# Splitting two GpSimd blocks of a planned transformer layer into two items each

### Which function is being tuned?

```python
def attn(x, ...):                                  # x is the normalised input
    Q, K, V = heads(x @ Wq + bq), heads(x @ Wk + bk), heads(x @ Wv + bv)
    logits = einsum('bqhd,bkhd->bhqk', Q, K) * scale
    attn = softmax(where(causal, logits, -inf))
    h = layernorm(x @ dp_w1 + dp_b1) * ln_g + ln_b
    drift = (gelu(h) @ dp_w2 + dp_b2)[..., 0]
    gate = tanh(gelu(drift[..., None] * g_w1[0] + g_b1) @ g_w2 + g_b2)[..., 0]
    out = einsum('bhqk,bkhd->bqhd', attn * gate[:, None, None, :], V)
    return out @ Wo + bo

x = x + attn(layernorm(x))
x = x + moe(layernorm(x))       # top 2 of 8 experts by group, and a shared expert
```

### What does the change do?

Two kinds of GpSimd item become two items each. The output projection's item `CP` keeps the product; the bias addition becomes an item `CQ` behind it. The item `VA`, which built the values of a group's four heads, becomes two items of two heads, and the semaphore that tells of built values is raised by the second. The scheduler's durations are 1330 and 1330 ns in place of 2600, and 730 and 730 in place of 1500. The projection's matmuls `CW` still follow `CP`, which is now the product alone; the residual `CX` and the next quarter's load `CO` follow `CQ`. The instructions on data, their operands and their counts are the same.

```diff
-                    add("PE", ("AV", n, t), 1380, due_v, [("WL", 0), ("AC", n, t), ("VA", n - 1, GROUPS - 1)], 1, FULL)
+                    add("PE", ("AV", n, t), 1380, due_v, [("WL", 0), ("AC", n, t), ("VA", n - 1, GROUPS - 1, PAIRS - 1)], 1, FULL)
...
     def values(n, g):
-        add("POOL", ("VA", n, g), 1500, at(n, g) - 4000, [("PK", K_HALVES), ("GL", n), ("PV", n - 1, g, NSTEP - 1)])
+        for p in range(PAIRS):
+            add("POOL", ("VA", n, g, p), 730, at(n, g) - 4000, [("PK", K_HALVES), ("GL", n), ("PV", n - 1, g, NSTEP - 1)])
...
-        add("PE", ("PV", n, g, s), 100 * len(kts) + round(cols * 4 / 2.4), due + 4000, ready + [("VA", n, g)],
+        add("PE", ("PV", n, g, s), 100 * len(kts) + round(cols * 4 / 2.4), due + 4000, ready + [("VA", n, g, PAIRS - 1)],
...
-        add("SP", ("CO", n, q), 5 * ISSUE, pre, [("CV", n, c), ("CW",) + prev + (QT - 1,), ("CP",) + prev, ("SR",) + back],
+        add("SP", ("CO", n, q), 5 * ISSUE, pre, [("CV", n, c), ("CW",) + prev + (QT - 1,), ("CQ",) + prev, ("SR",) + back],
             lands=4500)
-        add("POOL", ("CP", n, q), 2600, pre + 4000, [("CO", n, q)])
+        add("POOL", ("CP", n, q), 1330, pre + 4000, [("CO", n, q)])
+        add("POOL", ("CQ", n, q), 1330, pre + 4000, [("CP", n, q)])
         for i in range(QT):
             add("PE", ("CW", n, q, i), 950, pre + 7000, [("CP", n, q)], 1, FULL)
-            add("DVE", ("CX", n, q, i), 430, pre + 7000, [("CW", n, q, i)], frees=(("CW", n, q, i), None))
+            add("DVE", ("CX", n, q, i), 430, pre + 7000, [("CW", n, q, i), ("CQ", n, q)], frees=(("CW", n, q, i), None))
...
-            def build_values(item, n, g):
-                if n == 0 and g == 0:
+            def build_values(item, n, g, p):
+                if n == 0 and g == 0 and p == 0:
                     pool.wait_ge(ones_set, K_HALVES + 1)
...
-                if n:
+                if n and p == 0:
                     pool.wait_ge(pv_done, ((n - 1) * GROUPS + g + 1) * NSTEP)
-                for h in range(GROUP):
+                for h in range(2 * p, 2 * p + 2):
...
-                last.then_inc(va_built, 1)
+                if p == PAIRS - 1:
+                    last.then_inc(va_built, 1)
...
                 nc.gpsimd.tensor_tensor(oc[:], oc[:], lb[:], ALU.mult).then_inc(c_norm, 1)
+
+            def add_bias(item, n, q):
+                buf = q % 2
                 nc.gpsimd.tensor_tensor(x1[:, buf, :, :], x1[:, buf, :, :],
                                         bo[:].unsqueeze(1).to_broadcast([P, QT, E]), ALU.add).then_inc(c_norm, 1)
```

More of the change, by code:

```diff
@@ L361, in gate @@
         add("DVE", ("GK", n), 300, due, [("GJ", n)])
-        add("ACT", ("GL", n), 300, due, [("GK", n), ("VA", n - 1, GROUPS - 1)])
+        add("ACT", ("GL", n), 300, due, [("GK", n), ("VA", n - 1, GROUPS - 1, PAIRS - 1)])
     def values(n, g):
-        add("POOL", ("VA", n, g), 1500, at(n, g) - 4000, [("PK", K_HALVES), ("GL", n), ("PV", n - 1, g, NSTEP - 1)])
+        for p in range(PAIRS):
+            add("POOL", ("VA", n, g, p), 730, at(n, g) - 4000, [("PK", K_HALVES), ("GL", n), ("PV", n - 1, g, NSTEP - 1)])
     def maxima(n, g):
@@ L1199, in _ @@
                                     "GH": gate_hidden, "GJ": gate_dot2, "VA": build_values, "MK": mask,
-                                    "CP": normalise, "CK": rstd_c, "SX": scatter_tile, "GY": gather_tile,
+                                    "CP": normalise, "CQ": add_bias, "CK": rstd_c, "SX": scatter_tile, "GY": gather_tile,
                                     "CB": mix_one, "CC": mix_two,
```

### What did one profiled run look like?

How to read it: one execution, slowest core, us unless ns; L and a number is a source line. 1 busy time by engine, 2 the same in 40 slices (tenths; PEclk the granted TensorE clock), 3 DMA queues, 4 the chain that set the end, 5 groups by cost and what they waited for, 6 DMA issues and landing times.

```text
span 1822.4 us, 34371 instructions
## 1 busy us (share of the span) xinstructions
PE 1647.6 (90%) x12720; PEld 984.7 (54%) x12720; DVE 1299.1 (71%) x2528; ACT 1082.9 (59%) x1808; POOL 782.3 (43%) x1198
## 2 busy tenths in 40 slices
PE   7789889988997999899997999899998999979888
PEld 4344445434644566455654556555664557646677
DVE  4767767876796778786786767878687666944666
ACT  2556755575556655675547665586556765547432
POOL 4425522452236221632227861453218772247850
PEclk9799999999999999999998999999999999989999
DMA  4566655544346433543544764644535764336530
GB/s 150 163 178 193 173 159 165 168 134 114 105 121 175 138 114 103 161 127 107 153 122 135 213 190 133 180 112 113 167 90 164 217 184 140 85 102 209 156 107 13
DMA packets 192707, 261.24 MB, mean 143 GB/s; under 512 B 19616, under 2 KB 127264, under 8 KB 192544
## 3 DMA queue, kind: packets, MB, share of 16 engines
q1 hardware_dynamic: 181792, 229.67, 43.7%
q0 software_dynamic: 10752, 29.37, 5.5%
HBM read 130.98 MB, written 127.40 MB: 142 GB/s over the span
## 4 chain that ended last, share of the span: by engine, by line
PE 44%; DVE 13%; DMA 13%; POOL 12%; ACT 7%; issue 6%; SPq 5%; another core or an unknown queue 1%; POOLq 0%; DVEq 0%; ACTq 0%
PE ps_all L2026 9%; PE ps_all L1916 7%; DVE mx L1505 6%; PE ps_all L1864 5%; PE ps_all L1896 4%; PE ps_all L2057 4%; ACT probs L1314 4%; DMA qk_s<-ql 4%; POOL xs_s L1163 3%; PE ps_all L1848 3%; PE ps_all L1925 2%; PE ps_all L1834 2%; POOL yab L1175 2%; DMA yab<-ys_s,slot_u 2%; DMA x<-in_x 1%
## 5 line engine op out<-in xcount | busy, mean ns | idle before, releaser
L1505 DVE TENSOR_REDUCE mx<-ps_all 128x2 f32<-128x1024 f32 (+2 forms) x640 | 617.8, 1006 | 135.1 <-PE ps_all L1871 74.1
L1314 ACT ACTIVATE probs<-ps_all 128x1024 f32<-128x1024 f32 x576 | 572.1, 1027 | 197.2 <-PE ps_all L1896 185.4
L1131 POOL TENSOR_SCALAR_AFFINE_SELECT probs<-probs 128x512 f32<-128x512 f32 x256 | 161.3, 644 | 483.1 <-ACT probs L1314 481.9
L1864 PE MATMUL ps_all<-k_st,q_st 63*128 63x512 f32 (+3 forms) x1536 | 301.5, 427 | 57.0 <-ACT probs L1314 24.0
L1916 PE MATMUL ps_all<-probs,vaug 128*32 128x512 f32 (+3 forms) x3072 | 319.9, 516 | 31.2 <-POOL probs L1131 18.5
L1896 PE MATMUL ps_all<-q_st,k_st 64*128 64x512 f32 (+3 forms) x1536 | 260.6, 398 | 25.9 <-DVE mx L1505 11.3
L1864 PEld LDWEIGHTS ps_all<-k_st,q_st 63*128 63x128 f32 x1536 | 151.6, 194 | 178.2 <-ACT probs L1314 63.2
L1896 PEld LDWEIGHTS ps_all<-q_st,k_st 64*128 64x128 f32 x1536 | 129.3, 189 | 154.8 <-issue 64.3
L1760 DVE SCALAR_TENSOR_TENSOR act_t<-act_t,ps_all 128x256 f32<-128x256 f32 x168 | 70.3, 420 | 159.3 <-ACT act_t L1377 152.7
L2026 PE MATMUL ps_all<-w_hi,x2h 128*128 128x512 f32 (+1 forms) x480 | 167.5, 349 | 3.1 <-issue 1.0
L2026 PE MATMUL ps_all<-w_hi,x2l 128*128 128x512 f32 (+1 forms) x480 | 157.8, 329 | 0.0
(11 more groups left out here) (195 smaller groups left out, 2811.6 us busy)
## 6 DMA issues: line engine op xcount, KB each, us to landing
qk_s<-qh SPq DMA_DIRECT2D x116, 256.0 KB
q_st<-qk_s SPq DMA_DIRECT2D x128, 192.0 KB
k_st<-qk_s SPq DMA_DIRECT2D x128, 192.0 KB
xs<-xs_s SPq DMA_DIRECT2D x72, 256.0 KB
ys_s<-ysb SPq DMA_DIRECT2D x72, 256.0 KB
o_s<-o_sb SPq DMA_DIRECT2D x64, 256.0 KB
qk_s<-ql SPq DMA_DIRECT2D x57, 256.0 KB
xs_s<-ysb SPq DMA_DIRECT2D x20, 512.0 KB, 5.6
```

What stands on the lines that cost most here:

```text
L1131: last = nc.gpsimd.affine_select(out=block, in_=block, compare_op=ALU.is_ge, fill=0.0, base=0, pattern=[[0, GROUP], [1, P]], channel_multi ...
L1314: nc.scalar.activation(to, of, ACT.Exp, scale=DH ** -0.5).then_inc(freed[release[item][0]], 1)
L1505: last = nc.vector.tensor_reduce(to[:, :, p, qt % QPC], both[:, :, at:at + keys], X_AXIS, ALU.max)
L1864: last = mm(bank(item, j)[:, to:to + keys], q_st[r, q_half(n, g, c), p, qt % QPC * P:(qt % QPC + 1) * P], k_st[r, k_half(n, g, kc), p, 0:k ...
```

### How long did it take before?

| | |
|---|---|
| median of 3 runs | 1838.72 us (1830.59 to 1842.13) |
| profiled execution, its own time | 1824.13 us |
| its span | 1822.4 us |
| mean granted TensorE clock | 0.964 |
| TensorE matmul busy | 1647.6 us (90%) |
| TensorE weight load busy | 984.7 us (54%), overlapping the matmuls |
| VectorE busy | 1299.1 us (71%) |
| ScalarE busy | 1082.9 us (59%) |
| GpSimd busy | 782.3 us (43%) |

### What was expected?

TensorE, busy 1647.6 of 1822.4 us, was taken as the bound. Mask savings, earlier projection matmuls and a delayed bias addition summed to -3 us, 0.2%; the forecast was 1836 us, from 1816 to 1858.

### Did it help?

Run time went up by 1.6%.

The kernel with the change takes 1861.41 us (median of 10 runs, 1847.41 to 1873.95), beside 1829.88 us for the kernel before in its 10 runs: a ratio of 1.0164, 95% interval 1.0126 to 1.0202. It is slower by about 30 us, and above the predicted range, which ended at 1858 us. Executions of one kernel differ, and the two profiled ones lie wide apart: 51 executions of the kernel before on record have granted clocks from 0.950 to 0.965, 0.958 on average, and the profiled one had 0.964; 12 of the kernel with the change average 0.948, and the profiled one had 0.946. So the profiles differ by 47.7 us in span and the medians by 31.5 us.

A forecast was written before the change was run, and what follows sets the result against it.

The forecast's parts named there:

- That the instructions stay and the order is drawn anew: Whole kernel: every instruction stays as it was, but the static list scheduler draws the order on all engines anew.
- That the redrawn order moves the time by about 15 us in either direction: All engines: the redrawn order shifts kernel time by about 15 us either way, more than the summed -3 us.
- the sum: Whole kernel: the estimated gains and the cost of a delayed bias addition together give -3 us, 0.2%.
- the direct gain of 3 us: Whole kernel: the -3 us, 0.2%, summed from shorter mask delays, earlier projection matmuls and a delayed bias addition.
- That a mask behind a half block would save TensorE 3 to 4 us: GpSimd masks: halves cut 7 us of mask delay, of which perhaps half reaches TensorE, 3 to 4 us.
- That the projection's matmuls would come free sooner: Output projection on TensorE: the plan can place matmuls 1.3 us sooner, after the product alone, worth 1 to 2 us.
- That the bias addition might be put off and hold up the residual: Output projection: a later bias addition delays the residual, for which the next buffer load waits; costs 1 to 2 us.
- The named way to the slow side: TensorE's mask waits, 48.8 us, grow by half, giving about 1862 us; slower by over 1% had chance 0.24.

### Why was the prediction wrong?

The main cause: the change makes the kernel's static scheduler draw another order for all engines, and that order is worse by about 30 us. It isn't the split work on GpSimd. With the order of the other engines as changed, and the halves joined again on GpSimd, the kernel still took 1861.6 us (1.9% over the kernel before, interval 1.2 to 2.5%); with the old order everywhere and 33 blocks opened for other work on GpSimd alone, it took 1828.9 us (0.25%, interval -0.1 to 0.6%).

- **That the instructions stay and the order is drawn anew** is what happened, but for 11 more matmuls on zeros, which the plan places: the other engines have the same work, and on TensorE 738 of 2503 planned items left their old sequence.
- **That the redrawn order moves the time by about 15 us in either direction** is the step that failed: the direction wasn't open. Seven redrawn orders were measured. Four came from splits: both splits as in the change cost 1.64%, both with planned durations of 1280 and 1270 ns for product and addition 1.25%, the values alone 0.15%, product and addition alone 0.64%. Three had no split at all, only another planned duration for the values (1400, 1460 and 1600 ns in place of 1500): they cost 0.82%, 0.76% and 1.15%. None of the seven is faster, though the 0.15% can't be told from nothing. The six beside the change itself cost 0.80% or 14.5 us on average, so the size of 15 us was near, and its centre, which the sum put at nothing without giving a reason, was not. With a centre of 14.5 us, less the direct gain of 3 us, the forecast would have been about 1841 us on the 1829.9 us that the kernel before took beside the change (the forecast itself started from 1838.7 us, the median of three runs). The change is the slowest of the seven orders, about 15 us above the average of the other six.
- **That a mask behind a half block would save TensorE 3 to 4 us** wasn't borne out: opening the blocks in the old order changed the time by -1 to +10 us (the interval), and TensorE's waits put down to masks were 60.2 us there, after 48.8 us.
- **That the projection's matmuls would come free sooner** can't be put down to the split. TensorE's waits for the product fell from 12.0 to 2.3 us, but with nothing split and the values planned at 1460 ns they fell to 2.6 us as well, and in the old order with the blocks opened only to 7.8 us. No gain reached the end.
- **That the bias addition might be put off and hold up the residual** is small: VectorE's waits for it went from 3.6 to 5.4 us, and with the addition right behind the product again, where the trace shows no such wait, the kernel was as slow.
- **The named way to the slow side** was that TensorE's waits for masks grow by half and the kernel then takes 1862 us. Both numbers came out (48.8 to 71.8 us; 1861.4 us), but not the link between them, so that they met was luck. Of the 23 us, 12.7 us are waits of matmuls and the rest of weight loads, which overlap matmuls (53% and 90% of the span busy); and the waits of the same matmuls and loads for the exponentials ahead of the masks fell from 20.0 to 1.4 us, so that the two together grew by 4.4 us. With nothing split and values planned at 1400 ns the waits for masks were shorter than before (46.1 us) while the kernel was 0.82% slower. Waits for masks alone are longest in the four slowest kernels measured (65 to 72 us, beside 46 to 63 us in the others), but together with those for the exponentials they aren't (66 to 73 us, beside 48 to 78 us).

A sign of this could be read without the chip. The scheduler's own plan, from `plan_work()` of each kernel, has its last item end at 1835.2 us before and at 1844.4 us after the change, 9.2 us later, the most of the seven orders. It tells little beyond that: for the six others the planned end moves by -3.4 to +4.5 us, and they cost 3 to 23 us.

Where the lost time stands in the two profiles is clear: TensorE is busy 35.3 us longer and idle 12.4 us longer. Matmuls on zeros that the kernel puts into planned idle time are 4.0 us of the former (27.1 after 23.1 us); the others do the same work at a lower granted clock, on average 0.946 after 0.964, which with the two levels of the records (1.2 and 2.4 GHz) means 202 us at the lower level after 131. At one such place TensorE waited 1.04 and 1.63 us for exponentials within 5 us, and behind that eight matmuls took 1.78 us in place of 1.06. The Trainium skill ("TensorE: Matmul & The Clock Gate", section "Terms") takes the penalty as the throttled time multiplied by one minus the granted share; as an estimate by that page, 71 us more at half the clock cost 35 us. The trace's 31.3 us of longer busy time without the matmuls on zeros lie near it.

This pair of profiles shows the clock at its strongest. Over all executions on record the change stands 193 us at the lower level and the kernel before 153 us; 40 us more at half the speed are, as an estimate, 20 us, so about two thirds of the 30 us. For the rest the profiles show longer idle time: in the three of kernels with both splits, TensorE is idle for 184 to 187 us, and in the other kernels with a redrawn order, the kernel before and the one with its blocks opened for 168 to 176 us.

That the clock is the path by which a worse order costs time is read from these figures and wasn't isolated. Over the kernel before and the nine kernels in which the order of some or all engines differs, the mean time at the lower level by and large rises with the ratio, from about 152 to 193 us. Over 51 executions of the kernel before, all in the same order, the span rose by 0.35 us for each us at the lower level (correlation 0.70), which doesn't say which of the two brings the other. The run meant to isolate it, the old order without the matmuls on zeros, was inconclusive: in the profiles the clock fell to 0.955 and the other matmuls took 17.2 us longer, but 23.1 us of work had gone with it, and the time stayed (0.9985, interval 0.9957 to 1.0014). Also open is why none of the seven redrawn orders is faster. One explanation, which no run here tests, is that the numbers of the kernel before had been chosen for a fast order. Open too is whether two splits draw worse orders than none: 1.25 and 1.64%, both with the longer idle time, stand against 0.76 to 1.15%, which is too few to tell.

### What carries over to other kernels?

In a kernel whose order is drawn by a scheduler, a small local change is two changes, the local one and a new order, and they can be measured apart: hold the order and make the local change, or redraw the order with a planned number that no instruction uses. If such empty redraws cost 0.8 to 1.2%, as here, a difference of that size says nothing of the local change, and a forecast for it has to start from what a redraw costs, which here was 14.5 us on average over six and not nothing. A wait that grows along with the time isn't yet its cause; look whether a neighbouring wait of the same instruction shrank, and whether another slow kernel has it too. One profile of each kernel can overstate a difference: here the two spans were 47.7 us apart and the medians 31.5 us, so compare the clocks of all executions before the loss is divided by causes.

### What did the runs show of the hardware beyond that?

TensorE's idle time alone doesn't tell how long its matmuls take. With 173.6 and 174.8 us of it, the profile of the kernel with nothing split and values planned at 1400 ns and that of the kernel before differed by 28.8 us in TensorE's busy time, 7.6 us of it more matmuls on zeros, at mean granted clocks of 0.950 and 0.964. Short waits were enough to go with a fall of the clock: behind two of 1.04 and 1.63 us the mean granted clock of a piece of 10 us was 0.81. And 70 matmuls on zeros, put into planned idle time to fill it, went with a higher granted clock (0.959 with them and 0.953 without, on average over 13 and 10 executions) and yet were worth nothing in the time.
